# Slot rows that carry token, weight and place; expert results normed and written straight to the output; two experts' weights prepared during a scan

**Profile.** The page is one execution under the profiler, slowest core; times in us unless marked ns, Lnnn a source line. Parts: engine busy times, 40 slices in busy tenths (PEclk is TensorE's granted clock), DMA queues, the critical chain, the costliest instruction groups (busy, mean ns, idle before and its releaser), DMA issues. The chain is left out here.

```text
span 3122.7 us, 38369 instructions
## 1 busy us (share of the span) xinstructions
PE 2380.0 (76%) x12052; PEld 1892.3 (61%) x12052; DVE 1943.6 (62%) x4227; ACT 1640.7 (53%) x3727; POOL 1722.9 (55%) x1939
## 2 busy tenths in 40 slices
PE   6999996798898656978798577888976666563770
PEld 5888873686777535858687446776865322223770
DVE  4232224777678667774587657875787797883224
ACT  4444465566475545755465556574656555342332
POOL 1001022586568855975398647873887575762214
PEclk8999997799989866999799778999998777666885
DMA  3433112132313222232131321313212232124324
GB/s 143 169 142 105 61 54 93 43 100 61 106 42 105 88 72 78 80 96 79 56 102 44 105 78 53 114 59 100 79 44 68 61 81 75 51 71 143 130 81 99
DMA packets 118903, 266.13 MB, mean 85 GB/s; under 512 B 8652, under 2 KB 61602, under 8 KB 109102
## 3 DMA queue, kind: packets, MB, share of 16 engines
q1 hardware_dynamic: 115630, 256.85, 25.9%
q0 software_dynamic: 3072, 6.83, 1.0%
HBM read 215.36 MB, written 49.85 MB: 85 GB/s over the span
## 5 line engine op out<-in xcount | busy, mean ns | idle before, releaser
L1687 POOL TENSOR_TENSOR sb_sc<-sb_bc,sb_du 128x512 f32<-128x512 f32 x512 | 661.0, 1295 | 128.8 <-issue 35.1
L1700 POOL TENSOR_TENSOR sb_ya<-sb_ya,sb_sc 128x512 f32<-128x512 f32 x416 | 536.3, 1290 | 65.6 <-DVE sb_sc L1029 65.5
L547 PE MATMUL ps<-sb_w,sb_fa 128*128 128x256 f32 x2048 | 486.3, 381 | 1.2 <-ACT sb_fa L1334 1.0
L547 PEld LDWEIGHTS ps<-sb_w,sb_fa 128*128 128x128 f32 x2048 | 373.1, 191 | 44.1 <-ACT sb_fa L1334 1.8
L1456 ACT ACTIVATE ps<-sb_dl,sb_aneg 128x512 f32<-128x512 f32 x512 | 352.2, 689 | 88.6 <-DVE sb_sc L1029 76.7
L1019 DVE TENSOR_TENSOR_SCAN ps<-ps,sb_sc 128x512 f32<-128x512 f32 x256 | 313.4, 1225 | 110.8 <-ACT ps L1456 109.3
L1019 DVE TENSOR_TENSOR_SCAN ps<-ps,sb_hl,sb_sc 128x512 f32<-128x512 f32 x256 | 329.4, 1287 | 74.7 <-ACT ps L1456 74.5
L1029 DVE TENSOR_TENSOR sb_sc<-ps,sb_bc 128x512 f32<-128x512 f32 x512 | 345.0, 675 | 0.0
L1595 POOL TENSOR_SCALAR sb_g_rs<-sb_g_ss 128x2 f32<-128x2 f32 x160 | 31.7, 198 | 562.4 <-ACT sb_g0xh L1250 210.8
L1334 ACT ACTIVATE sb_fa<-ps,sb_b1n 128x256 f32<-128x256 f32 x512 | 210.7, 463 | 173.3 <-PE ps L344 172.9
L669 PE MATMUL ps<-sb_sc,sb_pack 128*128 128x512 f32 x192 | 154.0, 933 | 105.6 <-DVE sb_sc L1029 105.4
(11 more groups left out here) (351 smaller groups left out, 6198.3 us busy)
## 6 DMA issues: line engine op xcount, KB each, us to landing
sb_bc<-b_and_c SPq DMA_DIRECT2D x128, 512.0 KB, 5.0
sb_w<-w_parts SPq DMA_DIRECT2D x15, 2048.0 KB, 8.6
sb_wq<-w_qkv_parts SPq DMA_DIRECT2D x15, 1536.0 KB
sb_w<-in_w SPq DMA_DIRECT2D x16, 1024.0 KB
sb_yg<-in_mw SPq DMA_DIRECT2D x16, 1024.0 KB, 5.5
gate_z<-sb_xin SPq DMA_DIRECT2D x32, 256.0 KB, 2.6
sb_zt<-gate_z SPq DMA_DIRECT2D x32, 256.0 KB, 4.2
sb_ya<-in_w SPq DMA_DIRECT2D x4, 1024.0 KB, 5.8
```

Of the source, the lines that this page charges most:

```text
L547: ins = pe.matmul(acc[:, v * D:(v + 1) * D], fa[i % 3][:, h * 256 + v * 128:h * 256 + (v + 1) * 128], w2[:, 2 * f + h, :], start=(f == 0 a ...
L1687: p.tensor_tensor(db[m % RING], bc[:, i % 3, 0, :], du[:, c, :], ALU.mult).then_inc(S("bm"), 1)
L1700: p.tensor_tensor(ya[:, c, :], ya[:, c, :], db[m % RING], ALU.add).then_inc(S("ad"), 1)
```

**Timings so far.**

| what | value |
|---|---|
| time, median of 3 runs | 3122.37 us (3111.22 to 3123.09) |
| profiled execution, its own time | 3124.0 us |
| span of that execution | 3122.7 us |
| busy: PE, DVE, ACT, POOL | 2380.0, 1943.6, 1640.7, 1722.9 us |
| HBM traffic | 215.36 MB read, 49.85 MB written |

**Reference program.**

```
x = x + LN(encoder(LN(x)))      # 4 layers of linear attention and a 1024-wide FFN
x = x + LN(lora_ffn(LN(x)))     # a 256x256 product and 8 gated rank-16 terms
x = x + LN(mamba(LN(x)))        # 512 channels, 16 states, scan over 512 tokens
x = x + LN(moe(LN(x)))          # top-1 of 8 experts

# moe: tokens = LN(x), CAP = 320 slots for each expert
probs = softmax(tokens @ gate_w);  e = argmax(probs)
pos   = cumsum(one_hot(e)) - 1                  # place in the expert's slots
# tokens whose place is 320 or more reach no expert: their moe output is 0
out[t] = probs[t, e] * (relu(tokens[t] @ w1[e]) @ w2[e])    # w1 256x1024, w2 1024x256
```

**Change tried.**

**Slot rows.** `bt` and `bx` become parts of one tile `bb` with 516 floats a row: the normed token, x2, the gate weight, and the token's number minus 4096. All of a row goes to `expert_in` in the same four indirect DMAs of a unit (2064 bytes a row instead of 1024). POOL writes the number (one 128x4 instruction for each unit). Slots that no token takes stay zero, so their number is 0, which becomes 4096 when 4096 is added and lies outside the bounds of the last scatter. `x2` is stored to `out` itself in place of `x_late`: for a token without an expert that is the final value. The router's transposes go to the tile `zt`, since `bx` has to live until the scatter.

**Results.** No `expert_out`, no gathers, no last part. For each block of 128 slots DVE takes the result from PSUM, multiplies by the weight of the row and takes the statistics (`scaled`), POOL computes the scale (`scales`), ACT applies it (`applied`), DVE adds x2 (`finish`), and POOL scatters the rows to `out` by their numbers (`put_back`: 24 indirect DMAs in all). This runs for expert n-1 while PE works on later ones. SP loads x2, weight and number of an expert's 384 rows into `x2m` (`tokens`).

**Ahead.** The raw weights have memory of their own. Those of experts 0 and 1 (four loads of 1 MB) are issued after the fifth `bc` load of unit 6, and `high_first(0)`, `high_second(0)`, `high_first(1)`, `low_first(0)`, `low_first(1)`, `low_second(0)` are woven into the steps of the scan that runs between 2482 and 2619 of the trace before.

A scatter to `out` now stands between two experts' `low_first`. The diff at its core:

```diff
+ROW = 2 * D + 4
-        xsd = nc.dram_tensor("expert_in", [NSLOT, D], F32).ap()
-        ysd = nc.dram_tensor("expert_out", [NSLOT + 1, D], F32).ap()
+        xsd = nc.dram_tensor("expert_in", [NSLOT + 64, ROW], F32).ap()
-        bx = sbt(phase1, "bx", [128, 4, D])
-        bt = sbt(phase1, "bt", [128, 4, D])
+        bb = sbt(phase1, "bb", [128, 4, ROW])
+        bt, bx = bb[:, :, 0:D], bb[:, :, D:2 * D]
...
+        def ahead(off):
+            return tail(NB - 1, 3, 60.0) + off
...
@@ DVE @@
+            def experts_ahead():
+                yield ahead(30.0)
+                low_second(0)
+            def scaled(n):
+                v.wait_ge(S(f"d_g{n % 4}"), 16 * (n // 4) + 16)
+                if n >= 2:
+                    v.wait_ge(S(f"d_yo{n % 2}"), 48 * (n // 2))
+                for r in range(3):
+                    q, M, i = 3 * n + r, rows_at(r), (3 * n + r) % 6
+                    v.wait_ge(S("w2"), 4 * GROUPS + q + 1)
+                    v.tensor_scalar(yo[0:M, i, :], where["f2", q][0:M, 0:D], x2m[0:M, q, D:D + 1], None,
+                                    ALU.mult).then_inc(S("ys"), 1)
...
+                    k = own.tick(v.bn_stats(ost[0:M, i, :], yo[0:M, i, :]))
+                    k = own.tick(v.bn_aggr(omv[0:M, i, :], ost[0:M, i, :]))
...
+            def finish(n):
+                for r in range(3):
+                    q, M, i = 3 * n + r, rows_at(r), (3 * n + r) % 6
+                    v.wait_ge(S("oa"), q + 1)
+                    v.tensor_tensor(yo[0:M, i, :], yo[0:M, i, :], x2m[0:M, q, 0:D], ALU.add).then_inc(S("of"), 1)
             for n in range(E):
                 low_hidden(n)
                 if n:
+                    scaled(n - 1)
                     low_second(n)
-            for o in range(8):
...
+                    finish(n - 1)
+            scaled(E - 1)
+            finish(E - 1)
@@ ACT @@
+            def experts_ahead():
+                yield ahead(15.0)
+                high_first(0)
+                yield ahead(25.0)
+                high_second(0)
+                yield ahead(35.0)
+                high_first(1)
...
             for n in range(1, E):
                 if n + 1 < E:
                     high_first(n + 1)
                 hidden(n)
-                results(n - 1)
                 high_second(n)
+                applied(n - 1)
@@ POOL @@
+            def experts_ahead():
+                for n in range(2):
+                    yield ahead(20.0 + 20.0 * n)
+                    low_first(n)
+            def put_back(n):
+                p.wait_ge(S("ti"), n + 1)
+                for r in range(3):
+                    q, M, i = 3 * n + r, rows_at(r), (3 * n + r) % 6
+                    p.wait_ge(S("of"), q + 1)
+                    p.indirect_dma_start(
+                        out=out, out_offset=bass.IndirectOffsetOnAxis(ap=tid[0:M, q:q + 1].bitcast(U32), axis=0),
+                        in_=yo[0:M, i, :], in_offset=None, bounds_check=NB * T - 1,
+                        oob_is_err=False).then_inc(S(f"d_yo{n % 2}"), 16)
+            for n in range(1, E):
+                if n + 1 < E:
+                    low_first(n + 1)
+                scales(n - 1)
+                put_back(n - 1)
+            scales(E - 1)
+            put_back(E - 1)
@@ SP @@
+            for j in range(3):
+                slots(j)
+            tokens(0)
+            for j in range(3, 5):
+                slots(j)
             for n in range(E):
+                if n + 1 < E:
+                    tokens(n + 1)
                 if n + 2 < E:
                     expert(2 * n + 4)
                     expert(2 * n + 5)
-                for r in range(3):
...
-                    q.dma_start(ysd[at:at + M, :], yo[0:M, r, :]).then_inc(S("d_ys"), 16)
-            for o in range(8):
-                q.wait_ge(S("of"), o + 1)
-                q.dma_start(out[512 * o:512 * (o + 1), :].rearrange("(t p) d -> p t d", p=128),
-                            xr[:, 4 * o:4 * o + 4, :]).then_inc(S("d_out"), 16)
```

More of the change, by code:

```diff
@@ L71 @@
 K_SUM = 5.15
-AT_DVE = 0.9
+AT_DVE = 0.85
 TR2 = -3.09
@@ L1140, in unit_output, with low_second @@
                     v.tensor_copy(gidx[:, gcol], lin).then_inc(S("rd"), 1)
-            weave(weights(), *[inputs(g) for g in range(4)],
+            def low_second(n):
+                v.wait_ge(S("e2h"), n + 1)
+                v.tensor_tensor(flat(e2[1]), raw[(2 * n + 1) % 4], flat(e2[0]).bitcast(F32),
+                                ALU.subtract).then_inc(S("e2l"), 1)
+            def experts_ahead():
+                yield ahead(30.0)
+                low_second(0)
+            weave(weights(), *[inputs(g) for g in range(4)], experts_ahead(),
                   low_parts("tr1", lambda b, l, g: lay(b, l, BASE_A[b > 0][g] + TR_DVE)),
@@ L1516, in hidden, with applied @@
                     e.activation(eh[n % 2][0][:, f, :], where["f1", 8 * n + f][:, 0:CAP], ACT.Relu).then_inc(S("re"), 1)
[L1518 removed]
+            def applied(n):
                 for r in range(3):
[L1520 to L1526 removed]
+                    q, M, i = 3 * n + r, rows_at(r), (3 * n + r) % 6
+                    e.wait_ge(S("on"), q + 1)
+                    e.activation(yo[0:M, i, :], yo[0:M, i, :], ACT.Identity, bias=onm[0:M, i, :],
+                                 scale=ors[0:M, i, :]).then_inc(S("oa"), 1)
             for q in range(10):
@@ L1944, in unit_output, with expert, experts_ahead @@
                     q.wait_ge(S("xl"), u + 1)
-                    q.dma_start(rows_of(x2d, u), bx[:]).then_inc(S("d_late"), 16)
-            weave(started(), weights(),
+                    q.dma_start(rows_of(out, u), bx).then_inc(S("d_late"), 16)
+            def expert(i):
+                n, second = i // 2, i % 2
+                src = a["mw2"] if second else a["mw1"]
+                if n >= 2:
+                    q.wait_ge(S("e2l" if second else "e1l"), n - 1)
+                q.dma_start(raw[i % 4], src[n].rearrange("p k n -> p (k n)")).then_inc(S(f"d_x{i % 4}"), 16)
+            def experts_ahead():
+                yield ahead(0.0)
+                q.wait_ge(S("xm"), 4 * NB)
+                q.wait_ge(S("d_xo0"), 32 * NB)
+                q.wait_ge(S("d_xo1"), 32 * NB)
+                for i in range(4):
+                    expert(i)
+            weave(started(), weights(), experts_ahead(),
                   layer_weights("a", lambda b, l: max(after(b, l, BASE_A[b > 0][3] + 7.5, PARTS[0] + 8.5), PARTS[l] + 8.5 if b == 0 and l else -99.0)),
```

194 lines of the change are left out of this document (71 added, 123 removed).

**Forecast.** The last 89.1 us are a chain; PE bounds the expert stage, loads the stretch before, DVE the scan. 3122.7 - 80.3 - 25.1 - 12 + 10 = 3015.3 span, median 3015; range 3009 to 3021, with rivals 3004 to 3034.

**After the run.** The kernel now needs 3.4% less time.

The changed kernel takes 3017.17 us (median of 4, 3005.99 to 3017.84) where the kernel before takes 3121.46 (median of 4 beside it): a ratio of 0.9664, 95% interval 0.9633 to 0.9695. The profiled execution took 3017.16, its span 3015.9; the forecast was 3015.3 for the span and 3015 for the median.

The account below looks back on a forecast made before the run.

Parts of the forecast that it names:

- signs that I had named: Forecast wrong if encoder or other units differ by over 2 us in sum, or expert periods exceed 16.5 us.
- everything else: Encoder, other units and small changes outside the named stretches: 0 us, with 2 either way.
- The last part: Stretch behind PE's last matmul: gathers and rounds vanish, 89.1 us become 8.8, so -80.3 us.
- my upper end of 11: Behind the last matmul: 11 us instead of 8.8 if the last scatter takes 5 us to land.
- The expert stage: From up(0) to the last matmul: 159.1 to 134 us, about -25, with periods of 15.7.
- rival C: Expert stage: POOL's 1.7 us of slack is gone and POOL sets the periods, 13 us more: 3028; chance 0.08.
- The start: Slot loads ahead of up(0): no longer mixed with 4 MB of weights, -12 us, ends -9 to -14.
- The scan: Unit 6's scan with the splits of experts 0 and 1 woven in: +10 us, ends 2 and 17.
- rival B: Scan: DVE and POOL hold each other up, costing 18.5 us for 10: 3024; chance 0.17.
- A: Scan: takes the splits for little more than DVE's 2.3 us, +1 to +3: 3006 to 3008; chance 0.17.
- D: Expert stage: costly output scatters on POOL use up the 107 us gain, at about 6 us each; chance 0.02.

Follow-up runs that it names:

- e4: The changed kernel with the two planned times of the kernel before (BASE_T 43.45, AT_DVE 0.9): 3014.6 us.
- e8: The changed kernel with each of the 24 scatters to the output made a second time, to a scratch tensor: 3024.21 us, one run.
- e5: The changed kernel with ACT's high_first(n+2) ahead of applied(n-1) in place of behind it: 3008.53 us, one run.
- e6: The changed kernel with DVE's additions finish(n-1) ahead of low_second(n): 3011.84 us, one run.
- e7: The changed kernel with the last expert's split w2 in other memory, its low part made before down(6) ends: 3015.81 us, one run.
- e9: The changed kernel with the loads of x2m and expert 2's weights held back until all five slot loads have landed: 3011.09 us, one run.
- e11: The changed kernel with the edits of e1, e5 and e7 together, and the slot loads alone as in e9: 2989.22 us, ratio 0.9577 to the kernel before.
- e3: The changed kernel with only POOL's two low_first moved into later, plain steps of the same scan: 3022.16 us, one run.
- e1: The changed kernel with all six splits of experts 0 and 1 moved behind the scan, raw loads staying: 3004.82 us, ratio 0.9621 to the kernel before.
- e2: As e1, but the four raw weight loads also stand behind the slot loads in SP's queue: 3015.47 us, ratio 0.9664 to the kernel before.

**Why the prediction was right.**

The time was 3017.2 for a forecast of 3015. It was right by its terms, for no stage is off by more than 3 us; that the span came within 0.6 is luck, since +4.8 and -4.2 of such errors cancelled, and the runs of one kernel lie further apart. Two of the signs that I had named as showing the forecast wrong did come: the periods took 16.55 us (one of them 16.22) where 16.5 was the limit, and everything else differed by -3.4 where 2 was the limit. The first is a real miss, explained below; the second is inside the spread that e4 showed.

- **The last part**, -80.3 forecast, -81.1 measured. The chain behind the last matmul was worked out as 2.8 + 0.75 + 2.6 + landing. POOL's power is shorter in the narrow form (0.54 for 1.09), DVE's multiplication out of PSUM longer (0.48 for 0.38). The third scatter started at 5.5 for 6.15 and landed 2.3 later; the landing of 5 us that my upper end of 11 rests on is in no run's last part.
- **The expert stage**, 134 forecast, 135.7 measured. The sum held; one step of it did not. I took POOL's `low_first` as what comes next if something is late, with 1.7 us of slack (rival C). POOL kept its slack: it is 2.7 us in the trace, and 3.9 more a period used it up (e8). The 0.77 us came through ACT, which I had called roomy: it is, in sum, but it waits in order for a product that DVE holds up. e5 removed it by ACT's order alone, e6 by DVE's. The last down's 11 us, which I copied from before as its length, hung on the 4.4 us wait ahead of it: without the wait it took 8.2 (e7).
- **The start**, -12 forecast, -10.3. The last slots landed 12.2 us behind the last scatter's landing where I took about 10, so the 380 GB/s were too many. With `x2m` and the weights held back they landed after 9.8 and 11.0 (e9, e11).
- **The scan**, +10 forecast, +11.4. The sum is right, the working half. The place around the next unit's norm cost 4.6 (5 forecast), but 3.3 of it because DVE was held inside an instruction, not, as I had it, because POOL's power and ACT's exponential came late. That path gave 1.1 more, and `high_second(0)`, for which I had counted 1.9, gave 0.2 (e3). `low_first(1)` cost 4.5 where I took 1.5: I chose the low end because POOL has idle time, and the idle time is not what counts. `low_second(0)` cost 2.2 where I took 3.5: alone among plain steps it was not stretched. And the argument against rival B was wrong: that the subtractions kept their length before showed nothing, since in the trace before no `low_second` runs beside any POOL instruction. B's mechanism is at work in two of the places, at a price of 7.8 of its 18.5 us, so its time (3024) did not come. A is excluded: the splits were not covered (at the last step of the scan 11.9 us with them, 1.0 without, e1).
- **Everything else**, 0 forecast, -2.9 and -0.5; what e4 leaves of it is open.
- **D**, slower than before: a scatter costs POOL 0.97, and 24 more of them (e8) cost 7.4 us in all, far from 107.

The Trainium skill (GPSIMD Engine Reference, section 8, Key points) has the contention for DVE instructions with two SBUF inputs or in a 2-port mode. The rows agree: the convolution and `low_second` have two such inputs, the small operation at 3.81 us has one and would have to be of the second kind; scan and product, which read PSUM and one tile, kept 1.22 and 0.67 us beside `low_first` (e3). The Trainium skill (SBUF — State Buffer, Who interferes with whom) says that descriptors of a GpSimd DMA wait behind a DVE instruction in a 2-port mode, and infers that a tensor_tensor does not hold them up. Here one does: 3.23 for 1.04 us in e6, 2.12 for 0.97 in e1. The measurement decides; which access of the indirect DMA is held, no run shows.

**What to carry to other kernels.**

Work moved ahead belongs into a stretch in which everybody waits for the same thing, here the 13 us of waiting for the slots, and not into one where only the average shows room: there it cost 11 us, here 1.2, and even these because a subtraction held a scatter that others waited for. What has to go early is the load. When DVE and POOL both work on SBUF, look for an instruction that lasts microseconds longer than its twins without a wait in front of it. The one that starts second is held, most visibly when it is tiny, and the queue behind it, perhaps on a third engine, decides the price.

**What the runs showed of the hardware that I had not expected.**

- DVE's 128x4 operation of 0.17 us took 3.81 beside a 4.50 us subtraction on POOL; POOL's 64x1 product of 0.18 took 2.27 and its indirect DMA of 1.04 took 3.23 beside a 2.29 us subtraction on DVE. The first two end with their holder, the scatter 0.9 behind it. The long one is held too when it starts second: DVE's subtraction of 2.29 us took 6.22 beside POOL's (e2). DVE's statistics and its 128x1 operations kept their 0.43 and 0.15 us beside POOL's subtraction in the expert stage, so not every small one is held.
- The same 72 matmul instructions took 8.35 us without a stop (8.67 in the first down of most traces), 8.74 behind one of 0.77 (8.42 in about one of five), and 11.13 behind one of 4.38, with a granted clock of 1.00, 1.00 and 0.76.
- Executions of kernels that are alike up to unit 6's scan reached it between 2469.0 and 2488.8 us, so the time of one run tells little under 20 us here, while the expert stage took 134.9 to 136.6 in five kernels that are alike in it.
